# A graph network's edge stages: 256 of each block's 2048 source rows copied from a turned table in SBUF

### What does this kernel compute?

```python
h = relu(layernorm(x))                       # ahead of each layer
# layer 0:  msg = relu(h[src] + edge_attr_10 @ W_edge + b_edge);  aggr = segment_sum(msg, dst); ... batch norm
# layer 1:  msg = relu(concat(h[dst], h[src]-h[dst]) @ W1 + b1) @ W2 + b2;  out = segment_max(msg, dst)
# layer 2:  rst = segment_sum(((h @ W.T + b) * out_deg**-0.5)[src], dst) * in_deg**-0.5
# layer 3:  m = relu(h[src] + edge_attr_64) + eps; softmax over each dst's edges, weighted sum, MLP, batch norm
x = x + layer(h)
```

### Which lines change?

In all four edge stages the last 128 edges of each half of a block are no longer gathered. The table of a layer is also kept in SBUF as `columns`, 64 partitions (features) by 12,500 nodes, and ScalarE and VectorE copy one column at a time (64 partitions x 4 bytes) into the tile `picked`, at an address that a register holds. The addresses come from `where_d`, four times the source's number plus 8320, loaded as 16-bit numbers. Setup and node stages turn the table into `columns` on TensorE and copy it out on ScalarE. TensorE adds `picked` to the turned tile with one matmul. In stages 0 and 3 the attribute matmuls now stand ahead of the wait for the gathers. The scratch space of the dynamic DMAs goes from 65536 to 8192 bytes.

```diff
+TAIL = P
+FIRST = 8320
+COPIED = {0: (2, 2), 1: (2, 2), 2: (2, 2), 3: (2, 2)}
+BY_ACT = {0: (176, 176), 1: (152, 152), 2: (136, 136), 3: (160, 160)}
...
+        columns = sb("columns", [F, N])
+        column_bytes = columns[:].bitcast(U8)
...
-        def gather(g, table, idx, s):
+        def gather(g, table, idx, s, copied):
             for j in range(T):
                 for half in range(2):
-                    nc.gpsimd.indirect_dma_start(
+                    if j < T - 1 or half >= copied:
+                        nc.gpsimd.indirect_dma_start(
...
+        def pick(engine, copy, picked, names, lo, hi):
+            to = picked[:].bitcast(U8)
+            for k in range(lo, hi, 32):
+                _, places = nc.values_load_multi_w_load_instructions(
+                    names[0:1, k:min(k + 32, hi)], engines=(engine,), min_val=FIRST, max_val=FIRST + 4 * (N - 1),
...
+                for i, place in enumerate(places):
+                    half, e = divmod(k + i, TAIL)
+                    last = copy(to[half * F:(half + 1) * F, 4 * e:4 * e + 4], column_bytes[:, bass.ds(place - FIRST, 4)])
+            return last
+
+        def pick_act(picked, names, layer, par):
+            return pick(mybir.EngineType.Activation, nc.scalar.copy, picked, names, 0, BY_ACT[layer][par])
+
+        def pick_dve(picked, names, layer, par):
+            return pick(mybir.EngineType.DVE, same_values, picked, names, BY_ACT[layer][par], COPIED[layer][par] * TAIL)
...
+        def turn_tail(out, g, picked, copied, start):
...
+            return nc.tensor.matmul(out, ident[:], picked[:], start=start and copied == 2, stop=True, skip_group_check=True)
...
 # edge0, TensorE
+                            pe.wait_ge(gathered[par], GOT[par] * (it + 1))
+                            for j in range(4):
+                                mm = nc.tensor.matmul(in_order(zT[0])[:, j, :], g[par][:, j * P:(j + 1) * P], ident[:],
+                                                      start=False, stop=True, skip_group_check=True)
+                            mm.then_inc(z_ready[0][par], 1)
...
+                            pe.wait_ge(picked_act[par], it + 1)
+                            pe.wait_ge(picked_dve[par], it + 1)
+                            turn_tail(zT[1][:, HALF - TAIL:HALF], g[par], picked[par], COP[par], False
+                                      ).then_inc(z_ready[1][par], 1)
...
 # edge3, ScalarE and VectorE (edge1 and edge2: staggered(act, copies, give) and staggered(dve, copies, ...))
+                        def copies(it, par):
+                            act.wait_ge(names_in[par], 16 * COP[par] * (it + 1))
+                            wait_reuse(act, z_ready[Q - 1][par], it)
+                            act.sem_inc(act_picks, 1)
+                            pick_act(picked[par], names[par], 3, par).then_inc(picked_act[par], 1)
...
-                        staggered(act, exps, give)
+                        ahead(act, copies, exps, give)
...
-                        rounds(dve, both)
+                        staggered(dve, copies, both)
...
 # node stages, ScalarE
+                            for a in range(2):
+                                nc.scalar.copy(column_view(c, a), turned_view(pC, a)).then_inc(col_drawn, 1)
...
-    nc = bacc.Bacc("TRN2", target_bir_lowering=False, num_devices=1, dynamic_dma_scratch_size=65536)
+    nc = bacc.Bacc("TRN2", target_bir_lowering=False, num_devices=1, dynamic_dma_scratch_size=8192)
```

More of the change, by code:

```diff
@@ L26 @@
 I32 = mybir.dt.int32
+U16 = mybir.dt.uint16
+U8 = mybir.dt.uint8
 AX = mybir.AxisListType.X
@@ L82, in dram @@
         return nc.dram_tensor(name, shape, dt, kind="Internal").ap()
+    where_d = dram("where_d", (E,), U16)
     same_d = dram("same_d", (E,), BF16)
@@ L152, in gnn_kernel @@
         eps = sb("eps", [P, 1])
[L155 to L249, removed]
@@ new lines, in setup, with each, over_features, _ @@
+        def setup():
+            with Stage() as ctx:
+                W = E // P
+                d_cur = sb("d_cur", [P, W + 1], I32, ctx)
+                m_same = sb("m_same", [P, W], BF16, ctx)
+                m_reset = sb("m_reset", [P, W], BF16, ctx)
+                mean = sb("mean", [NP, NT], F32, ctx)
+                var = sb("var", [NP, NT], F32, ctx)
+                rstd = sb("rstd", [NP, NT], F32, ctx)
+                sq = sb("sq", [NP, NT, F], F32, ctx)
+                w_src = sb("w_src", [P, W], I32, ctx)
+                w_place = sb("w_place", [P, W], U16, ctx)
+                pT = [ps(f"setup_pT{i}", [P, 8, P], ctx) for i in range(2)]
+                s_src, s_place, s_placed, s_turned, s_drawn = (ctx.sem(f"setup_{n}") for n in (
+                    "src", "place", "placed", "turned", "drawn"))
+                s_dst, s_first, s_dve, s_sq, s_std, s_out, s_const = (
+                    ctx.sem(n) for n in ("setup_dst", "setup_first", "setup_dve", "setup_squares", "setup_std", "setup_out",
+                                         "setup_const"))
+                s_x = [ctx.sem(f"setup_x{k}") for k in range(PARTS)]
+                parts = [slice(k * NT // PARTS, (k + 1) * NT // PARTS) for k in range(PARTS)]
+                def each(name):
+                    return [f"{name}{k}" for k in range(PARTS)]
+                SD = steps("eps", *each("mean"), "mean_s", *each("centred"), "same", "reset", *each("var"), "var_s", "rstd",
+                           *each("h"))
+                def over_features(t, part):
+                    return t[:, part].unsqueeze(2).to_broadcast([NP, NT // PARTS, F])
+                with nc.Block() as block:
+                    @block.sync
+                    def _(sp):
+                        for k, part in enumerate(parts):
+                            sp.dma_start(X[:, part, :], node_view(x)[:, part, :]).then_inc(s_x[k], 16)
+                        sp.dma_start(w_src[:], src.rearrange("(p i) -> p i", p=P)).then_inc(s_src, 16)
+                        dv = dst.rearrange("(p i) -> p i", p=P)
+                        sp.dma_start(d_cur[:, 1:W + 1], dv).then_inc(s_dst, 16)
+                        sp.dma_start(d_cur[1:P, 0:1], dv[0:P - 1, W - 1:W], allow_slow_non_contiguous=True).then_inc(s_dst, 16)
+                        sp.wait_ge(s_dve, SD["same"])
+                        sp.dma_start(same_d.rearrange("(p i) -> p i", p=P), m_same[:]).then_inc(s_out, 16)
+                        sp.wait_ge(s_dve, SD["reset"])
+                        sp.dma_start(reset_d.rearrange("(p i) -> p i", p=P), m_reset[:]).then_inc(s_out, 16)
+                        for k, part in enumerate(parts):
+                            sp.wait_ge(s_dve, SD[f"h{k}"])
+                            sp.dma_start(node_view(table0)[:, part, :], HN[:, part, :]).then_inc(s_out, 16)
+                        sp.wait_ge(s_place, 1)
+                        sp.dma_start(where_d.rearrange("(p i) -> p i", p=P), w_place[:]).then_inc(s_placed, 16)
+                        sp.wait_ge(s_out, 16 * (2 + PARTS))
+                        sp.wait_ge(s_placed, 16)
+                    @block.gpsimd
+                    def _(pool):
+                        nc.gpsimd.memset(d_cur[0:1, 0:1], -1).then_inc(s_first, 1)
+                        nc.gpsimd.memset(ident[:], 0.0).then_inc(s_const, 1)
+                        nc.gpsimd.memset(halves[:], 0.0).then_inc(s_const, 1)
+                        nc.gpsimd.memset(before[:], 1.0).then_inc(s_const, 1)
+                        nc.gpsimd.iota(iota[:], pattern=[[1, P]], base=0, channel_multiplier=0,
+                                       allow_small_or_imprecise_dtypes=True).then_inc(s_const, 1)
+                        pool.wait_ge(s_const, 4)
+                        nc.gpsimd.affine_select(out=ident[:], in_=ident[:], compare_op=ALU.not_equal, fill=1.0, base=0,
+                                                pattern=[[-1, P]], channel_multiplier=1).then_inc(s_const, 1)
+                        nc.gpsimd.affine_select(out=before[:], in_=before[:], compare_op=ALU.is_gt, fill=0.0, base=0,
+                                                pattern=[[1, P]], channel_multiplier=-1).then_inc(s_const, 1)
+                        for n, off in enumerate((0, F, -F)):
+                            nc.gpsimd.affine_select(out=halves[:], in_=halves[:], compare_op=ALU.not_equal, fill=1.0,
+                                                    base=off, pattern=[[-1, P]], channel_multiplier=1).then_inc(s_const, 1)
+                            pool.wait_ge(s_const, 7 + n)
+                    @block.vector
+                    def _(dve):
+                        nc.vector.memset(eps[:], LN_EPS).then_inc(s_dve, 1)
+                        for k, part in enumerate(parts):
+                            dve.wait_ge(s_x[k], 16)
+                            nc.vector.tensor_reduce(mean[:, part], X[:, part, :], AX, ALU.add).then_inc(s_dve, 1)
+                        dve.wait_ge(s_dve, SD[f"mean{PARTS - 1}"])
```

(182 more changed lines are left out.)

172 lines of the change are left out of this document (116 added, 56 removed).

### Where does the old version spend its time?

One profiled execution on the slowest core, in us unless ns is written; L12 is line 12 of the kernel. 1 busy time (PEld: TensorE's weight loads), 2 busy tenths in 40 slices (PEclk: granted clock), 3 DMA queues, 4 the chain that ended last, 5 costly groups with the idle time before them and its releaser, 6 DMA issues. The chain is left out here.

```text
span 16753.7 us, 144683 instructions
## 1 busy us (share of the span) xinstructions
PE 6564.9 (39%) x36852; PEld 5710.0 (34%) x36852; DVE 6802.5 (41%) x7639; ACT 2370.5 (14%) x4095; POOL 12358.2 (74%) x13058
## 2 busy tenths in 40 slices
PE   4666666665333333333311111111113333343434
PEld 4566556664222222222211111111113333333333
DVE  5555555554333333333321111111125666666665
ACT  1111111111111111111100000000002222222222
POOL 6777777776677777777777777777777777777775
PEclk7766677666666666666655555555556666666666
DMA  3333333332344444444322222222225555555552
GB/s 98 97 97 97 97 97 97 97 97 64 83 106 106 106 106 106 106 106 106 87 58 66 66 66 66 66 66 66 66 56 135 145 145 145 145 145 145 145 145 84
DMA packets 2538218, 1664.67 MB, mean 99 GB/s; under 512 B 1744493, under 2 KB 2045976, under 8 KB 2538054
## 3 DMA queue, kind: packets, MB, share of 16 engines
q1 hardware_dynamic: 1666054, 616.14, 15.0%
q0 software_dynamic: 417408, 431.46, 14.6%
q10 hardware_dynamic: 454720, 616.68, 10.3%
HBM read 919.51 MB, written 743.50 MB: 99 GB/s over the span
## 5 line engine op out<-in xcount | busy, mean ns | idle before, releaser
L307 POOL DMA_INDIRECT e_g<-table,e_idx x9408 | 8876.2, 943 | 2937.1 <-issue 2840.7
L307 POOL DMA_INDIRECT e_g<-table,e_sd x3136 | 2962.5, 945 | 1037.7 <-issue 939.3
L825 PE MATMUL e_zT<-ident,e_g 128*128 128x128 f32 x3136 | 900.2, 384 | 2541.3 <-DMA e_g<-table,e_idx 2541.3
L328 DVE TENSOR_TENSOR_SCAN e_R<-e_same,e_R,e_gT 128x512 f32<-128x512 bf16 x392 | 501.8, 1280 | 3420.7 <-PE e_gT L738 3400.2
L535 DVE TENSOR_TENSOR e_hot_low<-e_numbers,e_low 128x1024 bf16<-128x1024 f32 x784 | 956.6, 1220 | 1749.3 <-PE e_cnt L441 1731.5
L738 PE MATMUL e_gT<-ident,e_g 128*128 128x128 f32 x1568 | 385.9, 428 | 3220.8 <-DMA e_g<-table,e_idx 3220.8
L825 PEld LDWEIGHTS e_zT<-ident,e_g 128*128 128x128 f32 x3136 | 735.4, 289 | 2578.5 <-DMA e_g<-table,e_idx 2347.5
L684 DVE TENSOR_TENSOR_SCAN e_R<-e_reset,e_R,e_zW 128x512 f32<-128x512 bf16 x392 | 501.7, 1280 | 2650.3 <-PE e_zW L641 2623.1
L738 PEld LDWEIGHTS e_gT<-ident,e_g 128*128 128x128 f32 x1568 | 307.5, 224 | 3292.1 <-DMA e_g<-table,e_idx 3292.1
L460 PE MATMUL e_zT<-e_eaT,e_wpad 80*128 80x128 f32 x6272 | 1411.1, 369 | 0.0
L959 ACT COPY e_o<-e_oT 128x512 f32<-128x512 f32 x784 | 458.6, 586 | 6684.2 <-PE e_oT L950 6681.7
(11 more groups left out here) (233 smaller groups left out, 10482.2 us busy)
## 6 DMA issues: line engine op xcount, KB each, us to landing
stream<-e_o ACTq DMA_DIRECT2D x1176, 256.0 KB, 3.7
e_same<-same_d SPq DMA_DIRECT2D x1568, 128.0 KB, 3.2
stream<-e_o ACTq DMA_DIRECT2D x392, 512.0 KB
e_g<-table,e_idx POOLq DMA_INDIRECT x9408, 2.5
own_at_start<-e_zero SPq DMA_DIRECT2D x196, 512.0 KB
e_own<-own_at_start SPq DMA_DIRECT2D x784, 128.0 KB
e_eh<-in_edge_attr SPq DMA_DIRECT2D x784, 128.0 KB
maxes<-e_max ACTq DMA_DIRECT2D x196, 512.0 KB
```

What stands on the lines that cost most here:

```text
L307: nc.gpsimd.indirect_dma_start(g[:, j * P + half * F:j * P + (half + 1) * F], None, table, IND(ap=idx[:, half * T + j:half * T + j + 1], a ...
L825: nc.tensor.matmul(in_order(zT[q])[:, jj, :], g[par][:, j * P:(j + 1) * P], ident[:], start=True, stop=False)
```

### How fast was the old version?

| what | value |
|---|---|
| median of 3 runs | 16,755.54 us (16,753.73 to 16,764.03) |
| profiled execution | 16,755.38 us, span 16,753.7 us |
| busy in the span | POOL 74%, DVE 41%, PE 39%, ACT 14% |
| gathers of the edge stages (L307) | 9408 + 3136, mean 943 and 945 ns |
| idle of POOL before them | 2937.1 + 1037.7 us, of it 2840.7 + 939.3 us "issue" |
| a gather's time from issue to landing, median | 2.5 us |
| ScalarE's copy of a 128x512 tile from PSUM (L959) | 586 ns, 784 of them |
| all DMA | 1664.67 MB, 99 GB/s |

### What was expected?

GpSimd's gathers were taken to bound the kernel. Over the four edge stages, 196 x (2.07 + 2.50 + 2.50 - 1.03) = 1,184 us saved, less perhaps 60 us for making columns, gave 15,640 us, range 15,150 to 16,900 us.

### Faster or slower?

Run time went up by 161.7%.

| | before | after |
|---|---|---|
| median (4 runs each) | 16,754.64 us | 43,850.99 us |
| ratio, with its 95% interval | | 2.617 (2.6124 to 2.6215) |
| profiled span | 16,753.7 us | 43,853.3 us |
| instructions | 144,683 | 366,752 |

The change made the kernel 27,096 us slower. These lines of the page after answer to the figures in the table of before: the span, the busy shares, and the costliest groups.

A forecast was written before the change was run, and what follows sets the result against it.

The forecast's parts named there:

- That gathers bound the kernel and that two fewer save 2.50 us a block: Edge stages: GpSimd's 16 gathers set a block's 19.97 us; 14 would take 17.47 us if nothing else binds.
- With the register loads I take 0.08 us a copy: Edge stages: estimated price of each of 256 tiny copies a block on ScalarE and VectorE, register load included.
- The copy itself: Tiny column copy on ScalarE or VectorE: some 0.05 us fixed on ScalarE, within 0.08 us a copy with register load.
- They use idle time, but only as much as there is: Edge stages: copies fit beside VectorE's and ScalarE's busy time, giving blocks of 17.9, 17.47, 17.47 and about 21 us.
- Register loads are not hidden: Copies on ScalarE and VectorE: strongest way to end slower, 0.13 us a copy, about 19,250 us; chance of slower 0.20.
- the even point: Price of a copy on ScalarE and VectorE at which the change neither gains nor loses: near 0.105 us.

### Why was the prediction wrong?

The prediction said 15,640 us (15,150 to 16,900) and a gain; the kernel took 43,851 us. The main cause is the loading of the copies' addresses into registers: 0.208 us for each of 256 registers a block, on the two engines' own sequencers, in which the engine stands idle. With the loads cut to one of 32 registers a block on each engine, and every copy kept, the kernel took 26,595 us, 17,256 us less.

- **That gathers bound the kernel and that two fewer save 2.50 us a block** was right. With the 256 single copies replaced by three wide ones, no register loads, and everything else of the change in place, the kernel took 14,828 us: 1,927 us less than before, where 784 x 2.496 = 1,957 us less some cost of the setup was to be expected.
- **"With the register loads I take 0.08 us a copy"** is the step that failed. It was an estimate from rows that held no register load: the spacing of two small VectorE operations (0.07 us) and the fixed part of a ScalarE copy (some 0.05 us). In the changed kernel a batch of 32 copies takes 8.75 us on either engine, 0.274 us a copy, over three times as much, of which about 3.1 us are ScalarE's copies and 5.6 us the load ahead of them. The forecast added a price for the copies and almost none for the loads. The Trainium skill, in "Runtime: NRT & Kernel Launch", section "Instruction fetch mechanics", puts the sequencer's register load at about 200 ns a register, also in bulk, and traces it to an access that makes a round trip. The runs here agree in the size: with the loads kept and the single copies nearly all replaced by wide ones, ScalarE stood idle for 6.40 us ahead of a batch with 32 registers and for 1.40 us ahead of one with 8, or 0.208 us for each register more, loaded from SBUF.
- **The copy itself** was priced too low as well, by little: with all 256 copies at fixed addresses and no loads, ScalarE started one every 0.096 us (176 in 16.95 us), where 0.08 us was to hold the load too. By the prediction's own way of adding up, 0.096 us gives ScalarE 19.6 us a block in stage 0 and changes no other stage, some 330 us in all (an estimate). The Trainium skill, in "ScalarE: Activation LUTs", section "What ACT_TABLE_LOAD costs", has an ACTIVATE with immediate scale and bias at 186 ns plus 0.833 ns an element, and lets consecutive ones overlap by about 93 ns; for four elements that makes 189 and 96 ns, and the 189 ns mean duration and 0.096 us spacing of these copies in the traces agree.
- **"They use idle time, but only as much as there is"** was carried out as busy time added up per engine, and that missed chains, apart from any price. The prediction had 17.9, 17.47, 17.47 and 21 us a block in the four stages. With copies at fixed addresses and no loads at all, a block took 32.6, 23.9, 19.8 and 26.1 us, 28.5 us more for the four together, and the kernel 21,039 us, not 15,640. In stage 0 ScalarE's own work is near 20 us, but its copies stand ahead of its copy of the turned attributes, TensorE's attribute matmuls wait for that, and ScalarE then waits 9.05 us for them. In stage 1 ScalarE's last copies wait 4.9 us for TensorE's result, in stage 3 VectorE waits up to 10.1 us for ScalarE's part of the softmax. A further 3 to 5 us were lost in every second block of stages 0, 2 and 3; the cause of that is open.
- **"Register loads are not hidden"** was named as the strongest way to end slower, and that is what happened. Its price, 0.13 us a copy and 19,250 us in all, was less than half of the real one, and the even point that it gave, 0.105 us a copy, shows how little room the forecast had; the chance of 0.20 for slower did not reflect that a term without any row carried the sign.

The ledger from before to after, each step a run: two gathers fewer with all else but the single copies and the loads, 16,755 to 14,828 us (-1,927); the 256 copies at fixed addresses, to 21,039 us (+6,211, of which some 98 x (3.3 + 3.9 + 4.6) = 1,156 us, an estimate, is the idle time once in two blocks of three stages); one load of 32 registers a block and engine and addresses from registers, to 26,595 us (+5,555, of which 784 x 32 x 0.208 = 5,218 us is an estimate for the load alone); all the other loads, to 43,851 us (+17,256). From the other side, keeping all loads and nearly none of the copies took 35,206 us, 20,378 us more than with neither. Copies alone (6,211) and loads nearly alone (20,378) come to 26,589 us, but together they cost 29,023 us. A likely reason is that either by itself fills some time in which a block waits for its gathers anyway; no run shows it.

That the price was the number of loads, and not of instructions to fetch or of dynamic addresses, is shown: with one load a block on each engine the copies, their register addresses and the 1500 packets of instruction fetch all stayed, and 17,256 us went. A register address by itself costs nothing that shows: in stage 2 ScalarE's 136 copies took 13.14 to 13.15 us with addresses from registers and 13.14 to 13.22 us with fixed ones, and VectorE's 120 took 8.88 to 8.94 us against 8.75 to 8.90 us.

### What carries over to other kernels?

A value that ScalarE or VectorE read from SBUF into a register cost about 0.2 us here, and the engine stood idle for most of it; a gather of 128 rows takes 1.25 us on GpSimd, and 128 register loads take 128 x 0.208 us, some 27 us, before anything is copied. So addresses by the hundred belong in a gather's indices, and registers in things done once a block. When the sign of a forecast hangs on an operation that no row shows, bound it from both sides, and keep the chances near even where the even point lies close to the estimate; and where work is put into an engine's idle time, follow what stands behind it in that engine's order, not only its busy share.

### What did the runs show of the hardware?

- A register load cost about as much on VectorE as on ScalarE: batches of 32 with their copies took 8.74 us (28032.06 to 28040.80) and 8.77 us (28025.24 to 28034.01), though the copies alone are shorter on VectorE (2.36 against 3.14 us). With nearly no copies, a batch of 32 took 7.2 us on VectorE and 6.8 us on ScalarE. ScalarE's gap stayed at 5.6 us whether VectorE was loading, scanning or, in stage 0, idle for 34.7 us, so the two did not visibly slow each other.
- In some stages ScalarE lost a few us once in two blocks, and the loop's body is two blocks. With copies at fixed addresses, its idle time before a block's copies alternates in stage 2, and does not in stage 1, whose loop body has more copies (304 on ScalarE against 272):

```profile
12012.99 13.14 ACT L371 COPY e_picked<-columns 64x4 uint8<-64x4 uint8 x136 [5.94 <-issue]
...
12030.72 13.22 ACT L371 COPY e_picked<-columns 64x4 uint8<-64x4 uint8 x136 [1.41 <-issue]
...
12052.21 7.90 ACT L371 COPY e_picked<-columns 64x4 uint8<-64x4 uint8 x82 [5.09 <-issue]
```

```profile
8015.48 14.66 ACT L371 COPY e_picked<-columns 64x4 uint8<-64x4 uint8 x152 [1.69 <-issue]
...
8039.18 14.67 ACT L371 COPY e_picked<-columns 64x4 uint8<-64x4 uint8 x152 [1.38 <-issue]
```

That is some 4 us every second block in stage 2; stages 0 and 3 are alike, with 1.6 and 4.9 us, and 2.2 and 6.8 us. In the changed kernel stages 0, 1 and 3 alternate, by some 2 to 3 us, and stage 2 does not. Both kernels moved some 1500 packets on the instruction queue. The kernels with wide copies, which moved 31 and 26, alternate by less than 0.5 us. So only the kernels with many instructions in a loop's body show it, and what decides between their stages is open; that the branch back is the cause was not tested by a run of its own. The Trainium skill, "Runtime: NRT & Kernel Launch", section "Instruction fetch mechanics", says that a taken branch to instructions outside the fetched pages makes the engine wait for them. That would fit the stages that alternate; stage 1 above shows no such wait.
- GpSimd's gathers kept 0.94 us and a spacing of 1.25 us with 8192 bytes of scratch space in place of 65536.
